# Tanh behind the first sigmoid, side products behind their copies, and a direct load of the first pairs

### What does this kernel compute?

```python
x = x + 0.5 * tanh(layernorm(x) @ W1 @ W2 @ W3 + bias)
x = x + attention(layernorm(x))
x = x + 0.5 * tanh(layernorm(x) @ W1 @ W2 @ W3 + bias)
```

```python
sim = q @ k.T / sqrt(8) / (abs(temperature) + 0.1)
scores = sum(alpha[:, f] * sin(2*pi * sim / freq[f] + phi[:, f]) for f in range(5))
w = sigmoid(scores)
w = w / (sum(w) + 1e-10)
out = layernorm((w @ v) @ Wo.T + bo) * gamma + beta
```

### What does the change do?

There are three parts.

First, the tanh of a half no longer stands between the sines and the sigmoids but behind the first sigmoid.

Second, TensorE's side products and VectorE's small operations get other places: products mostly later, VectorE's copies of the transposes earlier, two others (values, keys) later.

Third, the start. The first two pairs of row 0 are loaded straight from `q_hi`, `q_lo`, `k_sp` and the constants, by 64 small transfers on SyncE's queue (16 of constants and 24 of queries) and ScalarE's (24 of keys), and both halves' images are written behind them. Around this the query constants are filled by ScalarE in place of VectorE, and row 1's second normalisation and transposes go behind row 0's projections.

```diff
+            def first_pair_constants(pair):
+                for a in range(2):
+                    h = 2 * pair + a
+                    for c in range(2):
+                        to = slice(P // 2 * a + R * c + 3 * HD, P // 2 * a + R * (c + 1))
+                        sp.dma_start(qt[to, pair, :, :]..., q_const[HD * h:HD * (h + 1), :, :]...).then_inc(b_first[pair], 16)
+                        sp.dma_start(kt[to, pair, a, :]..., k_const[0:HD, c, :]).then_inc(b_first[pair], 16)
+            def first_pair_queries(pair):
+                for a in range(2):
+                    h = 2 * pair + a
+                    hi, lo = (t[HD * h:HD * (h + 1), :, :]... for t in (q_hi, q_lo))
+                    for c in range(2):
+                        for at, src in ((0, hi), (1, lo), (2, hi)):
+                            to = P // 2 * a + R * c + HD * at
+                            sp.dma_start(qt[to:to + HD, pair, :, :]..., src).then_inc(b_first[pair], 16)
+            sp.wait_ge(s_ones, 5)
+            first_pair_constants(0)
+            first_pair_constants(1)
+            sp.wait_ge(b_step, SPLIT_STEPS)
+            first_pair_queries(0)
+            first_pair_queries(1)
+            for slot in range(2):
+                sp.sem_inc(b_ld[slot], PAIR_DMAS * 16)
             write_image(0, 0)
+            write_image(0, 1)
             sp.wait_ge(b_cst, IMAGE_CONSTS * 16)
-            sp.wait_ge(s_ones, 5)
-            load_pair(0, 0)
-            load_pair(0, 1)
-            write_image(0, 1)
+            sp.wait_ge(b_img[0], IMAGE_DMAS * 16)
...
-            first_transposes(1, 4, 2)
             pe.wait_ge(f_c[0], 2)
             pe.wait_ge(s_tables, 1)
...
             for t in range(TC):
                 values(V_FIRST, 0, t)
+            first_transposes(1, 4, 2)
...
+                        if isinstance(b, int) and b == 0 and pair < 2:
+                            pe.wait_ge(b_first[pair], FIRST_DMAS * 16)
...
-            X_T_FROM, X_FF_FROM, V1_FROM, OUT_FROM = (set_of(m * BLOCKS) for m in (5, 13, 18, 29))
-            X1_T_FROM, X2_T_FROM, V0_FROM = (set_of(m * BLOCKS) for m in (4, 9, 13))
-            X2_FF_FROM, KEYS_FROM, QUERIES_FROM = (set_of(m * BLOCKS) for m in (17, 22, 28))
+            X_T_FROM, X_FF_FROM, V1_FROM, OUT_FROM = (set_of(m * BLOCKS) for m in (6, 15, 18, 33))
+            X1_T_FROM, X2_T_FROM, V0_FROM = (set_of(m * BLOCKS) for m in (4, 12, 16))
+            X2_FF_FROM, KEYS_FROM, QUERIES_FROM = (set_of(m * BLOCKS) for m in (20, 27, 35))
...
+            act.wait_ge(s_tables, 1)
+            act.activation(q_const, phi_s[:, :]....to_broadcast([P, NF, L]), ACT.Copy).then_inc(s_staged, 1)
             first_copy(0, 2, 2, hT[:, :].rearrange("p (t d) -> p t d", t=TC))
+            act.wait_ge(b_step, SPLIT_STEPS)
+            first_pair_keys(0)
+            first_pair_keys(1)
             first_copy(1, 4, 2, hTa[:, :].rearrange("p (t d) -> p t d", t=TC))
+            act.wait_ge(b_cst, IMAGE_CONSTS * 16)
...
                 sines(b, 0)
+                sigmoids(b, 0, range(0, 1))
                 if further:
                     act.wait_ge(a_ff, b + 1)
                     act.activation(wa[:, :, :], by_token(BK_B), ACT.Tanh).then_inc(a_th, 1)
-                sigmoids(b, 0)
+                sigmoids(b, 0, range(1, UNITS))
                 sines(b, 1)
+                sigmoids(b, 1, range(0, 1))
                 if not first:
                     x2_tanh(b)
-                sigmoids(b, 1)
+                sigmoids(b, 1, range(1, UNITS))
...
-                    if m == 2:
+                    if m == 1:
                         if not first:
                             copy_pv(b - 1, NQ - 1)
...
+                    if m == 7 and further:
+                        copy_x_transposed(b)
                     if m == 10:
...
-                        if further:
-                            copy_x_transposed(b)
...
-                    if m == 2:
+                    if m == 1:
                         copy_pv(b, 1)
...
-                    if m == 8 and further:
+                    if m == 5 and further:
                         copy_x1_transposed(b)
...
-                    if m == 18 and not last:
+                    if m == 20 and not last:
                         copy_values(b + 1, 0, BK_A)
-                    if m == 25 and further:
+                    if m == 27 and further:
                         take_keys(b + FIRST, BK_A)
```

More of the change, by code:

```diff
@@ L227, in build @@
         b_ld = [sem(f"b_pair_loaded_{slot}") for slot in range(2)]
+        b_first = [sem(f"b_first_row_pair_loaded_{slot}") for slot in range(2)]
         b_t = sem("b_angles_ready")
@@ L295, in build @@
         PAIR_DMAS = 6
+        FIRST_DMAS = 32
         LAST = B - 1
@@ L404, in load_pair @@
                                  k_d[2 * pair + a].rearrange("c r l -> (c r) l")).then_inc(b_ld[slot], 16)
+            def first_pair_constants(pair):
[3 more added lines that the diff above has]
+                        to = slice(P // 2 * a + R * c + 3 * HD, P // 2 * a + R * (c + 1))
+                        sp.dma_start(qt[to, pair, :, :].bitcast(F32).rearrange("r f l -> r (f l)"),
+                                     q_const[HD * h:HD * (h + 1), :, :].rearrange("r f l -> r (f l)")).then_inc(b_first[pair], 16)
+                        sp.dma_start(kt[to, pair, a, :].bitcast(F32), k_const[0:HD, c, :]).then_inc(b_first[pair], 16)
+            def first_pair_queries(pair):
+                for a in range(2):
+                    h = 2 * pair + a
+                    hi, lo = (t[HD * h:HD * (h + 1), :, :].bitcast(F32).rearrange("r f l -> r (f l)") for t in (q_hi, q_lo))
+                    for c in range(2):
+                        for at, src in ((0, hi), (1, lo), (2, hi)):
+                            to = P // 2 * a + R * c + HD * at
+                            sp.dma_start(qt[to:to + HD, pair, :, :].bitcast(F32).rearrange("r f l -> r (f l)"), src).then_inc(b_first[pair], 16)
+            sp.wait_ge(s_ones, 5)
[6 more added lines that the diff above has]
+                sp.sem_inc(b_ld[slot], PAIR_DMAS * 16)
             write_image(0, 0)
+            write_image(0, 1)
             sp.wait_ge(b_cst, IMAGE_CONSTS * 16)
-            sp.wait_ge(s_ones, 5)
-            load_pair(0, 0)
-            load_pair(0, 1)
-            write_image(0, 1)
+            sp.wait_ge(b_img[0], IMAGE_DMAS * 16)
             for r in range(FIRST):
@@ L900, in first_copy, with first_pair_keys @@
                 act.activation(dst, by_token(bank), ACT.Copy).then_inc(f_c[r], 1)
+            def first_pair_keys(pair):
+                act.wait_ge(s_ones, 5)
+                for a in range(2):
+                    h = 2 * pair + a
+                    for c in range(2):
+                        for at, n in ((0, 2 * c), (1, 2 * c), (2, 2 * c + 1)):
+                            to = P // 2 * a + R * c + HD * at
+                            act.dma_start(kt[to:to + HD, pair, a, :].bitcast(F32),
+                                          k_sp[HD * h:HD * (h + 1), n, :].bitcast(F32)).then_inc(b_first[pair], 16)
             def first_tanh(r, bank):
@@ L928, in sines, with sigmoids @@
                                    ACT.Sin, scale=-TWO_PI_DOWN).then_inc(b_sin, 1)
-            def sigmoids(b, half):
-                for u in range(UNITS):
+            def sigmoids(b, half, units):
+                for u in units:
                     h = half * UNITS + u
@@ L1052, in _ @@
                 nc.vector.tensor_copy(k_const[:, c, :], cst[:, C_KC0 + c:C_KC0 + c + 1].to_broadcast([P, L])).then_inc(s_staged, 1)
+            dve.wait_ge(s_ones, 5)
+            nc.vector.tensor_copy(itemp[:, 0:1], itemp[:, 1:2]).then_inc(s_tables, 1)
             first_x1(0)
             first_stats(0, 1)
-            nc.vector.tensor_copy(q_const, phi_s[:, :].rearrange("p (f o) -> p f o", o=1).to_broadcast([P, NF, L])).then_inc(s_staged, 1)
-            first_normalise(0, 1)
-            first_x1(1)
-            first_stats(1, 1)
             al = alpha_bc[:, 0:H * NF].rearrange("p (h f) -> p h f", h=H)
@@ L1063, in _ @@
             then_wait(nc.vector.tensor_scalar(a_neg, a_neg, -2.0, 1.0, ALU.mult, ALU.add))
-            first_normalise(1, 1)
+            first_normalise(0, 1)
             then_wait(nc.vector.tensor_tensor(a_abs, al, a_neg, ALU.mult))
-            dve.wait_ge(s_ones, 5)
-            nc.vector.tensor_copy(itemp[:, 0:1], itemp[:, 1:2]).then_inc(s_tables, 1)
+            first_x1(1)
+            first_stats(1, 1)
             def take_keys(n, bank):
@@ L1131, in _ @@
             split(0, first=True)
+            first_normalise(1, 1)
             copy_values(0, 0, V_FIRST)
```

1 line of the change is left out of this document (added).

### Where does the old version spend its time?

One profiled execution on the slowest core, in us unless ns is written; L12 is line 12 of the kernel. 1 busy time (PEld: TensorE's weight loads), 2 busy tenths in 40 slices (PEclk: granted clock), 3 DMA queues, 4 the chain that ended last, 5 costly groups with the idle time before them and its releaser, 6 DMA issues.

```text
span 3210.2 us, 30889 instructions
## 1 busy us (share of the span) xinstructions
PE 2164.8 (67%) x8193; PEld 1124.4 (35%) x8193; DVE 2754.2 (86%) x2413; ACT 2945.4 (92%) x2119; POOL 86.5 (3%) x77
## 2 busy tenths in 40 slices
PE   3677666776676766666766667666767666767664
PEld 2333333433333433333433334332334333333331
DVE  3988898988889888889888998889898888898785
ACT  1999999999999999999999999999999999999995
POOL 1000000000000000000000000000000000000000
PEclk7998898988999989899988989989889889999897
DMA  4443344434444433445334444344443334453320
GB/s 118 119 128 87 99 110 119 112 87 97 109 105 116 106 84 94 110 111 127 91 89 101 105 123 104 90 97 112 108 116 98 86 101 101 117 128 95 91 65 19
DMA packets 92951, 327.23 MB, mean 102 GB/s; under 512 B 23787, under 2 KB 24818, under 8 KB 70258
## 3 DMA queue, kind: packets, MB, share of 16 engines
q1 hardware_dynamic: 92914, 326.78, 40.8%
HBM read 219.23 MB, written 103.55 MB: 101 GB/s over the span
## 4 chain that ended last, share of the span: by engine, by line
ACT 57%; issue 21%; PE 12%; DVE 7%; SPq 1%; DMA 1%; ACTq 1%; DVEq 0%; POOL 0%; POOLq 0%
ACT sins L927 42%; ACT acc L934 12%; PE ps L657 6%; DVE acc L1262 5%; PE ps L665 4%; ACT L934 1%; PE ps L595 1%; PE ps L590 1%; SPq L381 1%; ACTq L925 1%; ACT L940 1%; ACT L946 1%; PE ps L586 0%; DMA kt<-k_image 0%; PE ps L601 0%
## 5 line engine op out<-in xcount | busy, mean ns | idle before, releaser
L927 ACT ACTIVATE sins<-ps 128x1536 f32<-128x1536 f32 (+1 forms) x1728 | 2314.1, 1503 | 156.8 <-PE ps L657 154.4
L657 PE MATMUL ps<-qt,kt 128*128 128x512 f32 x5120 | 1715.5, 447 | 617.4 <-ACT sins L927 502.1
L1262 DVE SCALAR_TENSOR_TENSOR acc<-acc,ratio,sins 128x2048 f32<-128x2048 f32 x768 | 1754.3, 2343 | 17.0 <-ACT sins L927 16.7
L657 PEld LDWEIGHTS ps<-qt,kt 128*128 128x128 f32 x5120 | 881.5, 198 | 1313.1 <-ACT sins L927 1089.8
L1262 DVE SCALAR_TENSOR_TENSOR acc<-sins,ratio 128x2048 f32<-128x2048 f32 x256 | 592.0, 2344 | 78.8 <-ACT sins L927 78.8
L665 PE MATMUL ps<-acc,v_s 128*32 128x512 f32 x2048 | 319.5, 744 | 267.7 <-ACT acc L934 267.3
L934 ACT ACTIVATE acc<-acc,alpha_s 128x2048 f32<-128x2048 f32 x256 | 488.1, 1989 | 0.4
L1144 DVE COPY o_sb<-ps 128x512 f32<-128x512 f32 x64 | 44.2, 691 | 248.3 <-ACT sins L927 172.8
L665 PEld LDWEIGHTS ps<-acc,v_s 128*32 128x32 f32 x2048 | 55.5, 120 | 521.4 <-ACT acc L934 403.1
L927 ACT ACT_TABLE_LOAD x32 | 41.1, 1283 | 43.3 <-PE ps L657 42.7
L869 POOL TENSOR_TENSOR rs<-var,mhalf 128x8 f32<-128x8 f32 x17 | 27.8, 1636 | 1701.0 <-DVE var L993 1701.0
(11 more groups left out here) (124 smaller groups left out, 719.7 us busy)
## 6 DMA issues: line engine op xcount, KB each, us to landing
qt<-q_image SPq DMA_DIRECT2D x512, 320.0 KB, 5.9
q_image<-q_hi SPq DMA_DIRECT2D x64, 640.0 KB
kt<-k_image SPq DMA_DIRECT2D x256, 128.0 KB, 6.8
k_image<-k_sp SPq DMA_DIRECT2D x192, 128.0 KB
q_image<-q_lo SPq DMA_DIRECT2D x32, 640.0 KB
oT_scratch<-o_sb SPq DMA_DIRECT2D x256, 16.0 KB
hc<-oT_scratch SPq DMA_DIRECT2D x16, 256.0 KB, 2.7
xc<-x_scratch SPq DMA_DIRECT2D x16, 256.0 KB, 2.7
```

Source lines behind the costliest of these rows:

```text
L657: mm = nc.tensor.matmul(ps[:, (s % SETS) * BANKS_SET + i, :], kt[:, slot, a, P * kb:P * (kb + 1)], qt[:, slot, f, :], start=True, stop=True)
L927: act.activation(ring[:, at:at + hi - lo, :], ps[:, bank:bank + hi - lo, :], ACT.Sin, scale=-TWO_PI_DOWN).then_inc(b_sin, 1)
L1262: ins = nc.vector.scalar_tensor_tensor(out=acc[:, unit, :], in0=before, scalar=ratio[:, h, f - 1:f], in1=sins[:, m % SINS, :], op0=ALU.mul ...
```

### How fast was the old version?

| | us |
|---|---|
| median of 3 runs | 3207.58 |
| lowest, highest | 3207.07, 3211.48 |
| the profiled execution | 3212.0 |
| its span, first to last instruction | 3210.2 |
| ScalarE busy | 2945.4 (92%) |
| VectorE busy | 2754.2 (86%) |
| TensorE busy with products | 2164.8 (67%) |
| mean granted clock of TensorE | 0.901 |

### What was predicted before the run?

ScalarE, 92% busy, was taken to bound the kernel. Savings of 139.7 (loop rows), 3.4 (rows 14, 15), 2.6 (row 0) and 16 (start) sum to 162 us: 3050 profiled, 3046 median; range 3028 to 3078.

### Faster or slower?

The kernel now needs 4.2% less time.

The changed kernel takes 3074.16 us (median of 4 runs, 3071.73 to 3075.59), the one before 3207.41 in the same comparison: a ratio of 0.9581, interval 0.9564 to 0.9598. That is 133 us less. The forecast was 3046; the time lies 28 us above it, inside the range of 3028 to 3078 but near its upper end, and the profile shows that one term of the sum has the wrong sign. The profiled execution took 3075.59 us.

A forecast was written before the change was run, and what follows sets the result against it.

The forecast's parts named there:

- Both small terms: Each loop-row half, on top of 91.17 us: 0.60 for the tanh and 0.56 for sine-slot waits, which grow to about 0.95.
- the slots: Rival: VectorE falls further behind, each half waits 2 us more for sine slots, 52 us, giving 3098; chance 0.09.
- the moved stall: Rival: one TensorE product still meets a late copy, about 4 us per row, 52 us, giving 3098; chance 0.06.
- The drain rival: A table load may hold ScalarE as long again as its own row; 37 us more saved, 3009; chance 0.03.
- the case with 0.02 in the chances: Rival: TensorE's clock comes out lower, the only case not expected to be faster; chance 0.02.
- The split ends: Start: projections begin 5 us earlier, so the split ends at 37.4 us and not 42.35.
- A transfer of eight partitions takes 0.33 us of SyncE's queue: Start: 24 query and 24 key loads take 8 us on each queue, 16 if the queues hold each other up.
- Angles can begin at 46 to 55: Start: TensorE's angles taken to begin at 48 us, first sine at 51 instead of 76.06, 25 us earlier.
- the prediction's own last sentence: Sign of failure: wrong if loop rows stay above 187 us or first sines come after 60.
- From 37.4 us, 2.4 + 5.4 + 0.5 MB land by 80 (at 194) to 98 (at 131 throughout); I take 90: Start: loads, images and x1 stores land at 90 us; row 0's first-half sines end at 137, not 152.9, gaining 16.
- Half of it is given back: Start: images and x1 store queue behind the direct loads, VectorE stops at sine 10; 16 us remain gained.
- start gains nothing: Rival: the first pairs' loads starve the image's, 16 us come back, giving 3062; chance 0.10.

The follow-up runs named there:

- e2: Kernel before with only the tanh moved behind the first sigmoid: 3163.71 us, ratio 0.986.
- e3: Kernel before with only the new places of TensorE's products and VectorE's small operations: 3104.74 us, ratio 0.9676.
- e6: Changed kernel without the 24 key transfers on ScalarE's queue, one run: 3072.28 us.
- e7: Changed kernel with its new preparation but the old image route, each pair read back from DRAM in 16 pieces of eight adjacent rows, one run: 3071.75 us.
- e13: Kernel of e7 with each piece taking rows r, r+4, ..., r+28 in place of eight adjacent ones, one run: 3062.2 us.
- e9: Changed kernel with each query transfer cut into five, one per frequency (120 transfers for 24), one run: 3119.49 us.

### Why was the prediction right where it was, and wrong where it was not?

**Loop rows: right, in size and mechanism.** Forecast 184.66 us, measured 184.24. Both small terms can be read in the half shown above. Slot waits: 0.87 us in this half and 0.99 in the second, forecast 0.95. The tanh costs 0.48 us from its start to the next start, not the 0.60 of its duration, since neighbours overlap. 91.17 + 0.48 + (0.87 − 0.39) = 92.13, against 92.33 forecast. The slot wait is not in one place: it stands in three steps of 0.2 to 0.4 us, and only the last is where the prediction expected most of it. The waits for additions, 24.8 us, and for angles, 16.9, are in the limits named (20 to 35, under 20). The rivals of the slots and the moved stall are refuted by those two numbers.

**The tanh: the mechanism right, the price a tenth low.** 1.43 us per load in place of 1.28; the expectations of e2 and e3 have 1.28 to 1.39. The drain rival would have brought another 37 us beside the loads' own; e2 measured 45.5 in all, so it falls.

**TensorE's clock: the case with 0.02 in the chances refuted.** The clock records of a trace hold two values, 1.00 and 0.50, and a stretch's figure is their mean. The 0.60 of the earlier trace rows stood behind TensorE's stop of 3 us for the copy. With the stop gone, the sines of a first half are granted 1.00 throughout, as the first row shows. A whole row of the batch is granted 0.94 (second row) where it was 0.91 in the kernel before (third), so the lower value still has a share; the mean over the execution is 0.922 where it was 0.901.

```profile
1570.00:1640.00 70.00, 52.19 (x183) 29.46 (x181) 68.22 (x39) 68.83 (x52) 0.00 (x0) 1.00 0.48 123
1565.70:1749.90 184.20, 131.15 (x511) 66.86 (x511) 171.39 (x150) 181.19 (x131) 4.94 (x4) 0.94 0.44 110
2023.00:2218.00 195.00, 134.23 (x511) 69.61 (x511) 171.63 (x151) 184.21 (x133) 4.94 (x4) 0.91 0.42 104
```

**The start: wrong, and with it 30 us.** The forecast was 17.3 us gained, with row 0's load and without its second half; measured are 13.7 lost. Step by step:

- The split ends at 38.0 (forecast 37.4): right.
- "A transfer of eight partitions takes 0.33 us of SyncE's queue": this step failed. The price came from stores of 16 KB to DRAM and was put on loads of 80 KB from SBUF to SBUF. Those took 1.45 us, 34.7 us for 24 where 8 or at most 16 were counted. The 24 key loads, 16 KB each, took 31.20 us of ScalarE's queue, and the copy of row 1's transposes, ready when TensorE was through with them at 40.2, had to wait behind them until 69.28. The step had taken the number of transfers and no bytes: 24 × 80 KB in 8 us would have been 245 GB/s, more than any row had shown (194 in the earlier trace rows, and 215 in the old loads themselves). What was not counted either: the 16 loads of constants hold the queue until 44.11, six microseconds past the split.
- "Angles can begin at 46 to 55": 79.03, and the first sine at 82.03. By the prediction's own last sentence, first sines after 60, this step is wrong.
- "From 37.4 us, 2.4 + 5.4 + 0.5 MB land by 80 (at 194) to 98 (at 131 throughout); I take 90": on this the 16 us of the sum rest, not on the first sine, and here bytes were counted. What failed is the rate: 2.4 MB of direct loads were given the 131 to 194 GB/s of the image and later traffic, some 12 to 18 us, and took 34.7 at 57 to 65 GB/s. The images behind them moved as forecast, at 160 GB/s. The x1 stores landed shortly before 119.89, some 29 us late; six of these are the constants'. (At 131 GB/s throughout, 8.3 MB give 101 and not 98; it changes nothing here.) Why the direct loads are so slow is what e6, e7 and e13 narrow down: not the second queue, not the source alone, but eight adjacent partitions.
- "Half of it is given back": right as a mechanism, and it turned a small gain into a loss. From landing to sine 16 it took the 3 us forecast (119.89 to 122.94), and from there to the end of the half 45.1 us passed, where 46 was counted.
- The rival "start gains nothing" (3062) names the right place, the first pairs' loads ahead of the image's writes, and is the nearest in time of the cases; its price, 16 us, was half of the true one, 31.

The other terms were off by +5.5, +0.6 and −0.4 us, and the overshoot in the loop hid a sixth of the miss. The start's own bounds were 10 us down and 8 up, and it came out 31 off. That the time lies in the range all the same is luck: its upper part was built for slot waits and not for this.

### What carries over to other kernels?

Before small transfers replace large ones, divide their bytes by the time you have counted and compare with the best rate that the trace shows. Passing this is not enough: take the rate from a row with as many partitions side by side, and where there is none, let the range be wider. Ask also what must be written anyway and now stands behind the new loads in the queue, and which engine waits for it. A smaller first piece of the old route (a quarter image) beat the new route by 23 us.

### What did the hardware show?

- Loads of eight adjacent partitions ran at 57 GB/s (SBUF to SBUF, e6) and 90 (from DRAM, e7), of eight partitions at distance four at 125 (from DRAM, limited by their issue, e13), and 32-partition loads at 215 (before). The queue showed this as 1.45 us of issuing per transfer in the first case and not at all in the second, 0.34 us, where only the landing was late.
- Issuing one transfer cost 0.33 us for a 16 KB store to DRAM (before), 0.66 us for a 16 KB load within SBUF (e9), 0.34 us for 80 KB of adjacent rows from DRAM (e7) and 0.65 us for 80 KB of spread ones (e13).
- DMAs issued on ScalarE's queue held ScalarE's computing: the copy at 69.28 was ready at 40.2 and stood some 29 us behind the 24 issues. The 42.70 us of idling in its row hold 11 us more, from before the first issue at 38.03.
- Neighbouring ScalarE operations overlapped by 0.09 and 0.11 us, and no such overlap stood across a table load: taking a load of 1.28 us away saved 1.43 (e2).
